# Unit 0 in two halves, the second xD from SBUF, and x of batch 1 in two transfers

### Which function is being tuned?

```python
Tb = T[fwd_steps - 1]                       # (8, 512, 512) out of (100, 512, 512), fp32
return x + jnp.einsum('bij,bjk->bik', Tb, x)  # x: (8, 512, 512), fp32
```

### What does the change do?

Unit 0 is turned into two PSUM banks: transposes 0 and 1 into one half of the bank of unit 0, 2 and 3 into a half of the bank of unit 1. After each half ScalarE cuts TH, VectorE cuts TL, and the first two high products wait for the first half of TH alone. The three filler products between the transposes and the first high products go to the warm-up instead. The transposes of unit 1 now wait for TL of unit 0. The second xD (half 1 of batch 0) is computed from xH in SBUF, not from its PSUM copy, so that this copy is dropped; GpSimd's TD of unit 1 waits until that xD is done. SyncE issues the first half of x of batch 1, the first two blocks of T of batch 1, the second half of x, and then the other two blocks.

```diff
@@ -28,7 +28,7 @@
     LEAN = 1.0 - 0.5 / RADIX
     BY_PE = N
     FIRST_X = [(0, 1), (1, 2), (2, 4)]
-    WARM, REWARM = 7, 3
+    WARM = 10
     HALVES = [slice(0, D // 2), slice(D // 2, D)]
 
     x_part = x.rearrange("b (p u) k -> b p u k", u=N)
@@ -61,15 +61,20 @@
         same = [ps(f"same{i}", [P, D]) for i in range(2)]
         diff = [ps(f"diff{i}", [P, D]) for i in range(2)]
 
+        first_halves = [(turned[:, 0, 0:2], slice(0, 2)), (turned[:, 1, 2:4], slice(2, 4))]
+
         last_diff = [diff[(UNITS - 1) % 2], same[UNITS % 2]]
 
         eye_step = sem("eye_step")
         itok_loaded = sem("itok_loaded")
         x_loaded = [sem(f"x_loaded{s}") for s in range(X_SLOTS)]
         first_x_loaded = [sem(f"first_x_loaded{i}") for i in range(len(FIRST_X))]
+        half_x_loaded = [sem(f"half_x_loaded{i}") for i in range(2)]
         T_loaded = [[sem(f"T_loaded{s}_{n}") for n in range(N)] for s in range(T_SLOTS)]
         turned_by_pe = sem("turned_by_pe")
         turned_by_dve = sem("turned_by_dve")
+        first_half_turned = sem("first_half_turned")
+        first_half_TH_ready = sem("first_half_TH_ready")
         TH_ready = sem("TH_ready")
         TL_ready = sem("TL_ready")
         TD_ready = sem("TD_ready")
@@ -134,8 +139,12 @@
         def half(tiles, h):
             return tiles[h // 2 % X_SETS][:, 2 * (h % 2):2 * (h % 2) + 2]
 
-        def load_x(eng, b, tiles=slice(0, N)):
-            eng.dma_start(x_sb[b % X_SLOTS][:, tiles], x_part[b, :, tiles]).then_inc(x_loaded[b % X_SLOTS], 16)
+        def load_x(eng, b):
+            eng.dma_start(x_sb[b % X_SLOTS][:], x_part[b]).then_inc(x_loaded[b % X_SLOTS], 16)
+
+        def load_second_x(eng, i):
+
+            eng.dma_start(x_sb[1][:, 2 * i:2 * i + 2], x_part[1, :, 2 * i:2 * i + 2]).then_inc(half_x_loaded[i], 16)
 
         def load_T(eng, t, b, blocks=range(N)):
             s = b % T_SLOTS
@@ -165,10 +174,13 @@
 
             t = matrix(itok_row[0:1, 0:1])
             load_T(sp, t, 0)
-            load_x(sp, 1)
+            load_second_x(sp, 0)
             sp.wait_ge(itok_loaded, 16)
-            for b in range(1, T_SLOTS):
-                load_T(sp, matrix(itok_sb[0:1, b:b + 1]), b)
+            t = matrix(itok_sb[0:1, 1:2])
+            load_T(sp, t, 1, range(2))
+            load_second_x(sp, 1)
+            load_T(sp, t, 1, range(2, N))
+            load_T(sp, matrix(itok_sb[0:1, 2:3]), 2)
             for b in range(T_SLOTS, B):
                 t = matrix(itok_sb[0:1, b:b + 1])
                 wait_turned(sp, (b - T_SLOTS + 1) * N)
@@ -189,7 +201,10 @@
 
             def cut_x_half(h):
                 b = h // 2
-                act.wait_ge(x_loaded[b % X_SLOTS], 16 * ((b - 1) // X_SLOTS + 1))
+                if b == 1:
+                    act.wait_ge(half_x_loaded[h % 2], 16)
+                else:
+                    act.wait_ge(x_loaded[b % X_SLOTS], 16 * ((b - 2) // X_SLOTS + 1))
                 if b >= X_SETS:
 
                     act.wait_ge(same_ready, (b - X_SETS + 1) * N)
@@ -200,7 +215,16 @@
                 act.wait_ge(xH_ready, 2 * h + 2)
                 if h:
                     act.wait_ge(xD_ready, 2 * h)
-                nc.scalar.activation(xH_copy[:], half(xH, h).bitcast(fp32), COPY).then_inc(xH_copied, 2)
+                nc.scalar.activation(xH_copy[:], half(xH, h).bitcast(fp32), COPY).then_inc(xH_copied, 1)
+
+            def cut_first_T():
+                for i, ready in enumerate((first_half_TH_ready, TH_ready)):
+                    bank, blocks = first_halves[i]
+                    if i == 0:
+                        act.wait_ge(first_half_turned, 1)
+                    else:
+                        wait_turned(act, 1)
+                    nc.scalar.activation(TH_r[0][:, 0, blocks], bank, COPY, scale=LEAN / RADIX).then_inc(ready, 1)
 
             def cut_T(U):
                 wait_turned(act, U + 1)
@@ -232,10 +256,9 @@
             act.dma_start(itok_sb[:], itok_row).then_inc(itok_loaded, 16)
             for u in range(N):
                 cut_first_x(u)
-            cut_T(0)
+            cut_first_T()
             copy_xH_half(0)
             cut_T(1)
-            copy_xH_half(1)
             seed(0)
             cut_T(2)
             cut_T(3)
@@ -282,6 +305,9 @@
 
             def cut_T(U):
                 pool.wait_ge(TL_ready, U + 1)
+                if U == 1:
+
+                    pool.wait_ge(xD_ready, N)
                 nc.gpsimd.tensor_tensor(TD_r[U // 2][:, U % 2], TH_r[U // 2][:, U % 2].bitcast(fp32),
                                         TL[U // 2][:, U % 2].bitcast(fp32), ALU.subtract).then_inc(TD_ready, 1)
 
@@ -317,10 +343,13 @@
                     dve.wait_ge(first_xL_ready, 2 * h + 2)
                 else:
                     dve.wait_ge(xL_ready, 2 * h - N + 2)
-                dve.wait_ge(xH_copied, 2 * h + 2)
+
+                if h != 1:
+                    dve.wait_ge(xH_copied, max(h, 1))
                 if h // 2 >= X_SETS:
                     dve.wait_ge(diff_ready, (h // 2 - X_SETS + 1) * N)
-                nc.vector.scalar_tensor_tensor(half(xD, h), half(xL, h).bitcast(fp32), -RADIX, xH_copy[:],
+                high = half(xH, h).bitcast(fp32) if h == 1 else xH_copy[:]
+                nc.vector.scalar_tensor_tensor(half(xD, h), half(xL, h).bitcast(fp32), -RADIX, high,
                                                ALU.mult, ALU.add).then_inc(xD_ready, 2)
 
             def turn(U):
@@ -331,6 +360,14 @@
                                     T_sb[b % T_SLOTS][:, n].rearrange("p (m c u) -> p m u c", c=Q, u=N)
                                     ).then_inc(turned_by_dve, 1)
 
+            def cut_first_T():
+                for i, ready in enumerate((first_half_TH_ready, TH_ready)):
+                    bank, blocks = first_halves[i]
+                    dve.wait_ge(ready, 1)
+                    cut = nc.vector.scalar_tensor_tensor(TL[0][:, 0, blocks], TH_r[0][:, 0, blocks].bitcast(fp32), -RADIX,
+                                                         bank, ALU.mult, ALU.add)
+                cut.then_inc(TL_ready, 1)
+
             def cut_T(U):
                 dve.wait_ge(TH_ready, U + 1)
                 nc.vector.scalar_tensor_tensor(TL[U // 2][:, U % 2], TH_r[U // 2][:, U % 2].bitcast(fp32), -RADIX,
@@ -381,17 +418,22 @@
                 for i in range(2):
                     for j in range(N):
                         nc.tensor.matmul(diff[i][:, j * P:(j + 1) * P], eye[:], eye[:], start=(j == 0), stop=(j == N - 1))
-                rewarm(WARM)
-
-            def rewarm(times):
-                for _ in range(times):
+                for _ in range(WARM):
                     nc.tensor.matmul(same[1][:, 0:P], eye[:], eye[:], start=True, stop=True)
+
+            def turn_first():
+                wait_T_loaded(pe, 0)
+                rows = T_sb[0][:, 0].rearrange("p (c j) -> p j c", j=N)
+                for j in range(N):
+                    done = nc.tensor.transpose(turned[:, j // 2, j], rows[:, j], eye[:])
+                    if j == 1:
+                        done.then_inc(first_half_turned, 1)
+                done.then_inc(turned_by_pe, 1)
 
             def turn(U):
                 s, n = U // N % T_SLOTS, U % N
                 wait_T_loaded(pe, U)
-                if U >= 2:
-                    pe.wait_ge(TL_ready, U - 1)
+                pe.wait_ge(TL_ready, max(U - 1, 1))
                 rows = T_sb[s][:, n].rearrange("p (c j) -> p j c", j=N)
                 for j in range(N):
                     done = nc.tensor.transpose(turned[:, U % 2, j], rows[:, j], eye[:])
@@ -402,8 +444,11 @@
                 p, i, s = U // 2 % T_SETS, U % 2, b % X_SETS
                 if U >= 2:
                     pe.wait_ge(seeded, U - 1)
-                pe.wait_ge(TH_ready, U + 1)
                 for j in range(N):
+                    if U == 0 and j < 2:
+                        pe.wait_ge(first_half_TH_ready, 1)
+                    else:
+                        pe.wait_ge(TH_ready, U + 1)
                     if n == 0:
                         pe.wait_ge(xH_ready, b * N + j + 1)
                     nc.tensor.matmul(same[U % 2][:], TH_r[p][:, i, j], xH[s][:, j], start=(j == 0), stop=False)
@@ -444,8 +489,7 @@
 
             pe.wait_ge(eye_step, 2)
             warm_up()
-            turn(0)
-            rewarm(REWARM)
+            turn_first()
             multiply_high(0)
             turn(1)
             multiply_low(0)
```

### Where does the old version spend its time?

The page is one execution under the profiler, slowest core; times in us unless marked ns, Lnnn a source line. Parts: engine busy times, 40 slices in busy tenths (PEclk is TensorE's granted clock), DMA queues, the critical chain, the costliest instruction groups (busy, mean ns, idle before and its releaser), DMA issues.

```text
span 102.4 us, 1799 instructions
## 1 busy us (share of the span) xinstructions
PE 95.8 (94%) x440; PEld 79.8 (78%) x440; DVE 86.9 (85%) x99; ACT 66.0 (64%) x86; POOL 72.7 (71%) x38
## 2 busy tenths in 40 slices
PE   4968999999999999999999999999999999999950
PEld 4957888868888888888888888888888888888840
DVE  0074798999999999999999999999999999993250
ACT  0765699659578685858585859587786858462100
POOL 2000548999989799897979797979798996918100
PEclk9999999999999999999999999999999999999999
DMA  1899999994899889897998489999899730405064
GB/s 48 299 223 407 343 219 214 378 310 125 355 319 293 273 261 326 273 315 207 353 336 274 98 284 352 294 349 255 266 304 323 226 147 19 189 3 205 0 276 134
DMA packets 20604, 25.28 MB, mean 247 GB/s; under 512 B 2290, under 2 KB 16882, under 8 KB 19698
## 3 DMA queue, kind: packets, MB, share of 16 engines
q10 hardware_dynamic: 3602, 15.34, 40.4%
q1 hardware_dynamic: 16992, 9.84, 36.7%
HBM read 16.78 MB, written 8.39 MB: 246 GB/s over the span
## 4 chain that ended last, share of the span: by engine, by line
PE 89%; DMA 5%; SPq 2%; DVE 0%; issue 0%
PE same L409 29%; PE same L420 28%; PE diff L431 28%; DMA T_sb<-T 5%; PE turned L397 2%; SPq L160 1%; PE same L388 1%; PE diff L441 1%; PE same L441 0%; SPq L146 0%; DVE out_sb L374 0%
## 5 line engine op out<-in xcount | busy, mean ns | idle before, releaser
L280 POOL TENSOR_TENSOR xL<-x_sb,xH 128x1024 fp32r<-128x1024 f32 x14 | 33.8, 2414 | 9.2 <-ACT xH L197 9.2
L293 POOL TENSOR_TENSOR TD_r<-TH_r,TL 128x1024 fp32r<-128x1024 f32 x14 | 33.8, 2415 | 2.5 <-issue 2.5
L409 PE MATMUL same<-xH,TH_r 128*128 128x512 f32 x128 | 34.5, 391 | 0.0
L420 PE MATMUL same<-xL,TL 128*128 128x512 f32 x128 | 34.4, 391 | 0.0
L431 PE MATMUL diff<-xD,TD_r 128*128 128x512 f32 x124 | 33.2, 390 | 0.1
L224 ACT ACTIVATE diff<-same 128x512 f32<-128x512 f32 x31 | 18.0, 582 | 22.2 <-PE same L420 22.2
L330 DVE STREAM_TRANSPOSE turned<-T_sb 128x512 f32<-128x512 f32 x28 | 29.1, 1085 | 0.0
L409 PEld LDWEIGHTS same<-xH,TH_r 128*128 128x128 f32 x128 | 23.9, 188 | 5.1 <-ACT TH_r L209 0.2
L420 PEld LDWEIGHTS same<-xL,TL 128*128 128x128 f32 x128 | 23.9, 188 | 4.9
L431 PEld LDWEIGHTS diff<-xD,TD_r 128*128 128x128 f32 x124 | 23.2, 188 | 5.3 <-issue 0.5
L350 DVE TENSOR_TENSOR out_sb<-x_sb,diff 128x512 f32<-128x512 f32 x31 | 21.0, 678 | 4.7 <-PE diff L431 4.7
(11 more groups left out here) (20 smaller groups left out, 18.7 us busy)
## 6 DMA issues: line engine op xcount, KB each, us to landing
out<-out_sb ACTq DMA_DIRECT2D x15, 512.0 KB, 5.1
T_sb<-T SPq DMA_DIRECT2D x112, 64.0 KB, 4.3
x_sb<-x ACTq DMA_DIRECT2D x6, 1024.0 KB, 6.3
x_sb<-x SPq DMA_DIRECT2D x1, 1024.0 KB, 10.0
x_sb<-x ACTq DMA_DIRECT2D x2, 256.0 KB, 3.7
x_sb<-x ACTq DMA_DIRECT2D x1, 512.0 KB, 4.6
T_sb<-T SPq DMA_DIRECT2D x2, 256.0 KB, 5.6
T_sb<-T SPq DMA_DIRECT2D x1, 512.0 KB, 6.8
```

What stands on the lines that cost most here:

```text
L280: nc.gpsimd.tensor_tensor(half(xL, h), x_sb[b % X_SLOTS][:, i:i + 2], half(xH, h).bitcast(fp32), ALU.subtract).then_inc(xL_ready, 2)
L293: nc.gpsimd.tensor_tensor(TD_r[s][:], TH_r[s][:].bitcast(fp32), TL[s][:].bitcast(fp32), ALU.subtract).then_inc(TD_ready, 2)
L409: nc.tensor.matmul(same[U % 2][:], TH_r[p][:, i, j], xH[s][:, j], start=(j == 0), stop=False)
L420: done = nc.tensor.matmul(same[U % 2][:], TL[p][:, i, j], xL[s][:, j], start=False, stop=(j == N - 1))
```

### What were the times without the change?

| what | value |
|---|---|
| median of 3 runs | 104.38 us (104.21 to 104.92) |
| the profiled execution's own time | 104.17 us |
| its span | 102.4 us |
| TensorE (PE) busy | 95.8 us, 94% |
| VectorE (DVE) busy | 86.9 us, 85% |
| GpSimd (POOL) busy | 72.7 us, 71% |
| ScalarE (ACT) busy | 66.0 us, 64% |
| chain that ended last | PE 89%, DMA 5%, SPq 2% |
| granted TensorE clock | full in all 40 slices |

### Faster or slower?

Faster: a run takes 0.54% less time than it did.

| | time | runs |
|---|---|---|
| before | 104.82 us median (103.96 to 106.02) | 22 |
| with the change | 104.06 us median (103.4 to 104.78) | 22 |

The ratio is 0.9946, 95% interval 0.9926 to 0.9966. Against 104.82 us that is 0.57 us gained, with 0.36 to 0.78 us inside the interval. Every ratio here is worked out from the executions that lie within 1.5% of the fastest of their kernel, and is not the quotient of the two medians, which lie 0.76 us apart (0.9927). The 22 runs of before include the three known ahead, whose median was 104.38 us; the median of all 22 stands 0.44 us higher.

What follows compares the result with a forecast made beforehand. The prediction took TensorE to bound the kernel from its first transposes nearly to the end. Its sum was 104.4 us less 0.5 us for the earlier first product, giving 103.9 us, range 103.4 to 104.5.

Steps and rivals of the forecast that it cites:

- TensorE bounds the kernel: From its first transposes at 8.01 us TensorE has queued work, so the first product's start and the feeding pace count.
- a lost shift: The forecast's proviso: the earlier start carries through to the end unless it is lost before 25 us.
- the first product would start 0.84 to 0.94 us after the first transpose: Unit 0 in halves: first product 0.5 to 0.6 us earlier than 9.45, with the first transposes at 8.01 us.
- the half of the transposes: Unit 0 on TensorE: two transposes done after about half of 0.75 us, near 8.40 us.
- Half a cut: ScalarE's cut of half of unit 0: an estimated 0.35 us, against 0.60 us for the whole cut.
- the product would start at 8.85 to 8.95 us of the span: First product on TensorE, unit 0: start near 8.85 to 8.95 us, before at 9.45.
- the three filler products only filled a wait: Fillers between unit 0's transposes and first products: they only filled the wait that the halves shorten.
- the wait of unit 1's transposes for all of TL of unit 0 costs nothing: VectorE's 0.69 us in two halves ends near 9.9 us, when TensorE has just finished four products of 1.20 us.
- the dropped copy of xH lies off the path: The dropped ScalarE copy is off the chain, which holds no ScalarE line; dropping it frees ScalarE.
- the second xD would come earlier by as much as the rest: Dropping the copy lets the second xD come about as much earlier as everything else.
- The feared other side: Second half of batch 1's x lands near 21 us, GpSimd 2 us late or more: 106 us; slower by over 1%: 0.08.
- The sum 104.4 - 0.5 = 103.9 us: Whole kernel: base time of 104.4 us less 0.5 us for the earlier first product.

### Why was the prediction right, and where it was off?

The main cause of the measured outcome is that the transposes of unit 0, the first 128 rows of T, and ScalarE's cut of them are done in two halves, so that the first products wait for the first half alone. In the traces of all four kernels with the halves the first product starts 1.02 to 1.03 us after the first block of T has landed; in all four with unit 0 whole, 1.48 to 1.49 us after it. From there on the chain is TensorE's to the end, but for 0.07 us near 23 us both before and after, so these 0.46 us come off the end: 90.35 to 90.47 us from landing to last sum with the halves, where the clock stayed up, against 90.78 to 90.83 us without. With everything but the halves the kernel took 104.89 us beside 105.03 for the kernel before, ratio 0.9999 (0.996 to 1.0037). The whole change measured 0.9946 (0.9926 to 0.9966), and 0.46 us of 104.82 would be 0.9956. That the halves hold nearly all of this is read from the traces: by their times, the three kernels that keep the halves and lack another part gained 0.20, 0.30 and 0.29 us, each with no gain still inside its interval. Where the rest of the 0.57 us lies, if it is there, is not shown.

Point by point:

- That TensorE bounds the kernel and that the start of the first product counts: borne out. The same products on TensorE make up the chain before and after, and the gap at its start is what shrank. The products on which a lost shift would have shown first, the diff products of unit 3, start 15.11 us after T's landing before and 14.67 us after it with the change.
- That the first product would start 0.84 to 0.94 us after the first transpose (0.5 to 0.6 us earlier than before): a little too much. It took 9.48 - 8.50 = 0.98 us and 0.46 us were gained. The term that was mis-sized is the half of the transposes: taken as about half of 0.75 us, the first two of the four took 0.52 us. Half a cut took 0.39 us, not the estimated 0.35: half the columns of a cut of 0.60 us saved 0.21 us, where the forecast had 0.25.
- That the product would start at 8.85 to 8.95 us of the span: it was 9.48, and 0.48 us of the difference is T's later landing in the profiled execution. A landing time from one trace is no base for an absolute time.
- That the three filler products only filled a wait: borne out. With them alone moved into the warm-up, the first product came 1.48 us after the landing as before, and the kernel took 104.82 us beside 104.9, ratio 1.0012 (0.9975 to 1.0049).
- That the wait of unit 1's transposes for all of TL of unit 0 costs nothing: borne out, by a margin of 0.12 us. TL was done at 10.21 and TensorE loaded the first weights of these transposes at 10.33. The low products came 1.68 us after the first product, before 1.66 us. The forecast had VectorE end near 9.9 us, just as the four products finish; by its own start of 8.85 to 8.95 us and their 1.20 us they would finish at 10.05 to 10.15 us.
- That the dropped copy of xH lies off the path: borne out in the traces, and in time within the interval of the kernel with everything but the halves (0.9999). That the second xD would come earlier by as much as the rest was too little: from T's landing it came after 4.05 us, before after 4.98 us, 0.93 us earlier and not 0.46. Nothing is gained by that: with halves and transfers but the copy kept it came after 4.80 us, and the first diff products after 6.26 us, with the whole change after 6.27 us. The second xD from SBUF took 1.22 us, as long as from PSUM, with GpSimd idle meanwhile (2.29 us until that xD). The Trainium skill says in "SBUF — State Buffer", section "Who interferes with whom", that a VectorE instruction with two SBUF inputs contends with a GpSimd instruction that reads SBUF; the change keeps the two apart, so no run here shows it.
- The feared other side, the second half of x landing near 21 us and a time of 106 us: it did not come. The two halves, issued at 4.34 and 10.93, took 8.2 and 5.7 us; so the second, with half the bytes, took 5.7 us and not the 10.0 us of the whole transfer before, and landed near 16.6, just ahead of its cut at 16.89. In the kernel with halves and transfers but with the copy kept it came late and ScalarE waited 0.17 us, but GpSimd, busy until 19.36, took up that cut over 1 us after it was done.
- The sum 104.4 - 0.5 = 103.9 us against 104.06 measured: the medians lie 0.76 us apart (0.57 by the ratio, 0.36 to 0.78), up to 0.26 us more than forecast, and the base of three runs, 104.38, lay 0.44 us under the median of 22. The two errors partly cancel, so that the sum came within 0.16 us is in part luck.

What stays open is whether the two transfers save something in those executions where T lands early. In the three traces with the halves or the fillers changed but x of batch 1 in one transfer, that transfer, issued near 4.33, took 10.5 us and so landed near 14.8; in the trace of before it took 10.0 us and landed near 14.3. With the halves the cut of x comes 6.04 us after T's landing, so with T at 8 us and x at 14.3 it would be due at 14.0 and would have to wait. In the changed kernel the first half of x had landed near 12.5, 2 us ahead of its cut. No trace here has the halves, x in one transfer and an early T, so this is argued, not shown. The two kernels with the halves and x in one transfer gained 0.20 us (ratio 0.9981, 0.9948 to 1.0014) and, with the second xD from SBUF, 0.29 us (0.9972, 0.9943 to 1.0002), less than the whole change, as such a loss would have it; but the intervals overlap with that of the whole change.

### What carries over to other kernels?

Where one engine is busy from its first real work to the end, look at the chain from the last landing to that work: each wait there is paid once, in full, and splitting the first unit so that the next engine can start on a half recovers part of it: here 0.46 of the 1.44 us between the first transpose and the first product, as two of four transposes took 0.52 of 0.75 us and half a cut 0.39 of 0.60 us. Before moving such work, follow the second path that feeds the bounding engine some 10 us later (here GpSimd's four operations in a row), because a shift counts only if that path moves as well. To compare traces of which each begins with a transfer of uncertain length, measure from its landing, not from the start of the span.

### What did the hardware show that was not expected?

The landing of T's first block, 256 KB, issued at the same time in all eight traces (2.79 to 2.82 us), took between 5.15 and 6.58 us. This spread of 1.4 us is three times the gain of the change. With x of batch 1 in two transfers it landed at 8.45, 8.47, 8.59 and 9.13 us, in one transfer at 7.97, 8.61, 9.26 and 9.39 us, so that four traces of each do not tell whether the order of the transfers moves it.

The block did not have the DMA engines to itself. In the changed kernel they moved only packets of ScalarE's queue, which brings x of batch 0, from 3 to 5 us, at a DMA share (the busy share of the 16 engines) of 0.92 and 0.95. From 5 to 6 us ScalarE's queue took 33% and SyncE's, with T, 67% of the engines' time. After 6 us only SyncE's queue had packets, at a share of 0.81, 0.80 and, from 8 to 9 us, 1.06 with 430 GB/s. The Trainium skill says in "DMA: Bandwidth & Descriptors", section "Issuing engines are not separate DMA queues", that transfers issued by different engines interleave on the same 16 DMA engines. The stretch from 5 to 6 us, with packets of both queues and a DMA share of 0.99, agrees with it. What makes one landing later than another was not tried.

In the changed kernel without the two transfers, TensorE's granted clock fell from full to 0.50, that is from 2.4 to 1.2 GHz, between about 11 and 15 us of the profiled execution. TensorE had been idle for 2.15 us before the transposes, and again 0.23 us before the first product. The last sum came 91.91 us after T's landing where the other kernels in halves took 90.35 to 90.47: 1.4 to 1.6 us lost. The kernel with the transfers alone had been idle for 2.1 us as well, with the fillers behind the transposes, and kept the full clock. The granted clocks of the other executions do not show that moving the fillers makes this likelier: of 72 executions of the five kernels that have them in the warm-up one shows a mean granted clock under 0.985 (this one, 0.977), and of 82 on record of the three kernels that keep them behind the transposes three do (0.983 to 0.984, all of the kernel before, at 106.40 to 107.62 us).
